# The pair products of a feature-interaction kernel read their first operand from a PSUM bank that ScalarE fills

**Trace summary.** The page is one execution under the profiler, slowest core; times in us unless marked ns, Lnnn a source line. Parts: engine busy times, 40 slices in busy tenths (PEclk is TensorE's granted clock), DMA queues, the critical chain, the costliest instruction groups (busy, mean ns, idle before and its releaser), DMA issues.

```text
span 774.9 us, 10207 instructions
## 1 busy us (share of the span) xinstructions
PE 709.2 (92%) x2612; PEld 485.6 (63%) x2612; DVE 575.0 (74%) x1364; ACT 436.0 (56%) x1524; POOL 485.6 (63%) x406
## 2 busy tenths in 40 slices
PE   0286899999999999999999999999999999999998
PEld 0244576767676767676655567776676767677544
DVE  2244798998999998999853355897999898998300
ACT  2023475767676767676722354766676767678201
POOL 5815568686868687878761256487878686455200
PEclk9988999999999999999999999999999999999999
DMA  5138221313131313131312011222232313100000
GB/s 191 38 100 298 56 70 25 100 25 100 25 100 25 101 25 102 24 101 24 102 28 69 0 42 17 68 48 78 48 78 47 79 47 79 43 1 1 0 1 0
DMA packets 58169, 46.59 MB, mean 60 GB/s; under 512 B 37910, under 2 KB 40560, under 8 KB 57856
## 3 DMA queue, kind: packets, MB, share of 16 engines
q1 hardware_dynamic: 52066, 41.14, 19.2%
q0 software_dynamic: 5632, 1.33, 2.1%
q10 hardware_dynamic: 414, 3.48, 1.2%
HBM read 8.95 MB, written 0.00 MB: 12 GB/s over the span
## 4 chain that ended last, share of the span: by engine, by line
PE 42%; POOL 19%; DMA 11%; SPq 10%; DVE 7%; issue 7%; ACT 3%; POOLq 0%; DVEq 0%; ACTq 0%
POOL rows_in L615 12%; PE ps_z L315 10%; PE ps_y L286 8%; PE ps_y L287 8%; PE ps_y L288 8%; POOL sums L640 7%; PE ps_x L271 4%; SPq L203 3%; DVE sums L428 3%; PE ps_tail L297 3%; DVE prod L449 2%; DMA x_t<-rows_in 2%; DMA rows_in<-table,idx 2%; DMA first<-x_t 2%; DMA x_t<-x_t 2%
## 5 line engine op out<-in xcount | busy, mean ns | idle before, releaser
L640 POOL TENSOR_TENSOR sums<-sums,scaled 128x512 f32<-128x512 f32 x224 | 289.0, 1293 | 188.3 <-ACT scaled L505 174.6
L428 DVE SCALAR_TENSOR_TENSOR sums<-ps_y,x_g,sums 128x128 f32<-128x128 f32 x1152 | 315.2, 339 | 69.8 <-PE ps_y L288 60.7
L286 PE MATMUL ps_y<-k_hi,x_hi 128*128 128x512 f32 x640 | 321.1, 502 | 1.5 <-DVE x_lo L453 1.5
L505 ACT ACTIVATE scaled<-ps_y,x_g 128x128 f32<-128x128 f32 x896 | 250.5, 392 | 100.3 <-PE ps_y L288 98.1
L287 PE MATMUL ps_y<-k_lo,x_hi 128*128 128x512 f32 x640 | 253.6, 396 | 0.0
L288 PE MATMUL ps_y<-k_hi,x_lo 128*128 128x512 f32 x640 | 253.1, 395 | 0.0
L505 ACT ACTIVATE sums<-ps_y,x_g 128x128 f32<-128x128 f32 x512 | 146.4, 372 | 141.6 <-PE ps_y L288 140.9
L615 POOL DMA_INDIRECT rows_in<-table,idx x176 | 195.7, 1112 | 43.0 <-issue 30.0
L449 DVE TENSOR_TENSOR prod<-second,first 120x512 f32<-120x512 f32 x112 | 128.8, 1150 | 53.3 <-DMA first<-x_t 45.2
L286 PEld LDWEIGHTS ps_y<-k_hi,x_hi 128*128 128x128 f32 x640 | 121.5, 190 | 63.8 <-issue 20.4
L287 PEld LDWEIGHTS ps_y<-k_lo,x_hi 128*128 128x128 f32 x640 | 121.7, 190 | 53.4 <-issue 28.3
(11 more groups left out here) (52 smaller groups left out, 115.7 us busy)
## 6 DMA issues: line engine op xcount, KB each, us to landing
second<-x_t SPq DMA_DIRECT2D x112, 240.0 KB, 3.6
first<-x_t SPq DMA_DIRECT2D x48, 80.0 KB
rows_in<-table,idx POOLq DMA_INDIRECT x176
gram<-k ACTq DMA_DIRECT2D x1, 2560.0 KB, 12.2
x_t<-x_t SPq DMA_DIRECT2D x32, 80.0 KB
k_sb<-k SPq DMA_DIRECT2D x1, 2560.0 KB
blocks<-x_g SPq DMA_DIRECT2D x128, 10.0 KB
x_t<-rows_in SPq DMA_DIRECT2D x32, 27.5 KB
```

Source lines behind the costliest of these rows:

```text
L286: pe.matmul(y[:], hi, k1_hi[:, ks], start=True, stop=False)
L428: dve.scalar_tensor_tensor(out=acc, in0=y, scalar=s, in1=acc, op0=ALU.mult, op1=ALU.add).then_inc(mac_done, 1)
L505: ins = act.activation(dst[:, i * H:(i + 1) * H], ps_y[q % YR][:, i * H:(i + 1) * H], ACT.Copy, scale=x0_g[:, g % GR * DG + j, n * MB + i: ...
L640: pool.tensor_tensor(dst, dst, scaled[:, add % SR, :], ALU.add).then_inc(pool_added, 1)
```

**Timings so far.**

| what | value |
|---|---|
| time, median of 3 runs | 776.3 us (775.84 to 778.0) |
| the profiled execution's own time, and its span | 776.81 us, 774.9 us |
| TensorE (PE) busy, share of the span | 709.2 us, 92% |
| VectorE (DVE) | 575.0 us, 74% |
| ScalarE (ACT) | 436.0 us, 56% |
| GpSimd (POOL) | 485.6 us, 63% |
| mean granted TensorE clock, as a share of full speed | 0.986 |
| products, line 449: 112 of them | 128.8 us busy, 1150 ns mean, 670 / 692 / 2349 ns least / median / most |
| idle time of VectorE ahead of them | 53.3 us, of which 45.2 us waiting for `first` |
| scaling activations, line 505 | 392 and 372 ns mean, four per bank |

**Reference program.**

```python
B, M, D = 512, 40, 16                 # batch, fields, embedding width
e = stack([tbl_f[ids[:, f]] for f in range(40)], axis=1)      # B x 40 x 16
x, outputs = e, []
for k in (k0, k1, k2):                # 128x40x40, 128x128x40, 128x128x40
    x = einsum('bhd,bmd,ohm->bod', x, e, k)
    outputs.append(sum(x, axis=-1))
h = concatenate([*outputs, dense_ctx], axis=1)                # B x 400
h = maximum(h @ W_top1 + b_top1, 0)
h = maximum(h @ W_top2 + b_top2, 0)
y = h @ W_top3                        # B x 1
```

**Modification.** During group g, after the scaling of bank 33 and ahead of that of bank 35, ScalarE copies `first` of group g+2 into the bank `ps_z` (`first_out`). It does so for the groups 2 to 8 and 11 to 15; groups 0, 1, 9 and 10 read `first` in SBUF as before. The products of the twelve groups read the bank. The load of the next group's `first` waits for the copy, no longer for the last product; the loads of `second` that stand ahead of it in SyncE's order keep their waits.

```diff
+FIRST_Q = 34
...
+IN_SBUF = (0, 1, TURN + 1, TURN + 2)
+IN_PSUM = tuple(L for L in range(G) if L not in IN_SBUF)
...
             def load_first(L):
-                if L:
+                if L and L - 1 in IN_PSUM:
+                    sp.wait_ge(first_copied, IN_PSUM.index(L - 1) + 1)
+                elif L:
                     sp.wait_ge(prod_ready, L * NPAIR)
...
             def product(L, t):
-                if t == 0:
+                if t == 0 and L in IN_PSUM:
+                    dve.wait_ge(first_copied, IN_PSUM.index(L) + 1)
+                elif t == 0:
                     dve.wait_ge(first_in, 16 * SH * (L + 1))
...
-                dve.tensor_tensor(prod[:, t % PR, :], second[:, t % SLOTS, :], first[:], ALU.mult).then_inc(prod_ready, 1)
+                dve.tensor_tensor(prod[:, t % PR, :], second[:, t % SLOTS, :],
+                                  ps_z[0:ROWS, :] if L in IN_PSUM else first[:], ALU.mult).then_inc(prod_ready, 1)
...
+            def first_out(L):
+                act.wait_ge(first_in, 16 * SH * (L + 1))
+                act.wait_ge(prod_ready, L * NPAIR)
+                if L == TURN + 3:
+                    act.wait_ge(y_ready, 1)
+                act.activation(ps_z[0:ROWS, :], first[:], ACT.Copy).then_inc(first_copied, 1)
...
                     if g + 1 < G and q == X1_HIGH_Q:
                         x1_high(g + 1)
+                    if g + 2 in IN_PSUM and q == FIRST_Q:
+                        first_out(g + 2)
```

More of the change, by code:

```diff
@@ L136, in build @@
         first_in = sem("first_in")
+        first_copied = sem("first_copied")
         second_in = [sem(f"second_in{i}") for i in range(SLOTS)]
```

**After the run.** The kernel now needs 11.8% more time.

The changed kernel takes 868.6 us (863.8 to 870.14, 4 runs) against 776.07 us before (774.4 to 778.0, 4 runs): a ratio of 1.118, 95% interval 1.113 to 1.124, slower by 92.5 us. The profiled execution took 870.0 us and has a span of 868.1 us, against 774.9 us before, which is 93.2 us more. The mean granted clock of TensorE fell from 0.986 to 0.929.

What follows compares the result with a forecast made beforehand. TensorE, busy 92% of the span, was taken to bound the kernel's middle. Per group 6.3 us late plus 0.4 us catching up less 0.7 us small waits gave 6.0 us, in 12 groups 72 us: 848 us; predicted 850, range 828 to 885.

Steps and rivals of the forecast that it cites:

- The main cause: ScalarE, between scaling banks 33 and 35: waits in order for group g+2's operand, so TensorE stops; slower, chance 0.95.
- The pause: TensorE ahead of the next group's bank 0: resumes at about 223.9 us, 6.3 us late, in each of 12 groups.
- catching up: After TensorE resumes: 0.4 us more per group goes while ScalarE catches up on bank 36.
- what the landing hangs on: Operand lands 17.3 us after group g+1's seventh product ends; with that product at 0.7 us, at 222.1 us.
- the clock: TensorE's granted clock around the pauses: the prediction has no term for it.
- The small waits: TensorE's small waits on VectorE: some 0.7 us per group vanish, taken off the loss.
- The products: VectorE, seven per group: about 0.7 us each with one operand in PSUM, against mean 1.15; gains little.

**Why the prediction was right, and where a step of it was not.**

**The main cause, and it was called.** ScalarE runs in order, and the copy put a wait for an operand of group g+2 between its scalings of banks 33 and 35 of group g. The operand lands only when group g+1 has begun, so bank 35 stays unread and TensorE stops ahead of the next group. The number that shows it: the kernel before with only this wait added, without the copy and without any PSUM operand, took 875.45 us against 775.34 us, which is the whole loss of the changed kernel (868.6 us) and 6.9 us more. The reverse shows it too: with the copy moved behind bank 4 of the next group, and every copy and every product in PSUM kept, the kernel took 764.1 us. By the Trainium skill, "PSUM — Partial Sum Buffer", section "Engine vs sequencer instructions", the queues of ScalarE, VectorE and GpSimd are strict FIFO; the trace agrees, with 88.3 us of ScalarE's waiting ahead of eleven copies while banks 35, 36 and 38 lay ready.

**The pause: forecast 6.3 us per group plus 0.4 us of catching up, measured 7.9 us.** Ten groups paused for 7.6 to 8.2 us, one for 3.6 us, and one not at all: ahead of its copy group 9, longer by the top layers, gave the operand time to land. That the sum came out close to the forecast, 82.4 us against 12 x 6.7 = 80 us, is luck: the pauses were longer than forecast and fewer. Of the catching up only about 0.1 us showed at full clock: from the start of bank 0 to that of bank 3 it was 2.76 us in the kernel with filled pauses, and 2.65 us in the kernel before (217.62 to 220.27).

**The step that failed: what the landing hangs on.** The prediction had the transfers start with the seventh product's end, and took 1.6 us off because that product gets shorter. They start with the last gather. GpSimd issues two gathers behind each of five additions and the eleventh behind the sixth; in the group of the changed kernel that was read, the scatter (the first of the transfers) went out 1.4 us after the last gather's issue had ended and 5.2 us after the seventh product's end. In the kernel's code the scatter waits for the gathers and for the products of an earlier group, not for this seventh product. The loads behind it do wait for that product, but it had ended at 206.40 us in the kernel before, and they were issued from 215.98 us on. So nothing came earlier: the operand landed 6.2 us after the time at which the next group's bank 0 would have started without the pause (389.23 - 383.02, where 383.02 is the last pass's start plus the 0.23 us from pass to pass). Before the change it was the same (223.74 - 217.62 = 6.1). And 6.2 + 0.60 for the copy + about 1.1 for bank 35 is the pause of 7.9 us. With eight gathers in place of eleven, which leaves the embeddings of each group's last rows stale, the same changed kernel took 792.4 us, and the scatter was issued before the seventh product ran. The two events that the prediction tied together, the seventh product's end and the scatter, stood 2.1 us apart in one stretch of the trace; the gather's issue that ended between them, at 207.19 us, is not in the prediction.

**The term left out: the clock.** The prediction took nothing for it. In a pause of 7.9 us the granted clock fell to half, 1.2 GHz, and it was still there when work began again, so banks 0 to 3 of the next group took 5.07 us from first to last start where 2.76 us do at 2.4 GHz. TensorE's busy time rose by 22.0 us. With ten of the pauses filled by matmuls without use the mean granted clock was 0.982, near the 0.986 of before, and the changed kernel took 851.1 us, 17.5 us less, though ScalarE waited as long as ever. The Trainium skill, "TensorE: Matmul & The Clock Gate", section "HAM oscillation — how this bites in real kernels", describes a loop in which every wait for data lets the clock fall and each next piece of work starts at half speed, at a cost of half the time spent so; the trace agrees in the main, with 2.3 of the 5.07 us lost; in the run with eight gathers the clock fell after nine of ten waits.

**The small waits.** Forecast: 0.7 us per group back, 8 us in all. Measured: the waits for VectorE's reductions fell from 16.5 to 3.4 us, 13.1 us. Together: 82.4 + 22.0 - 13.1 = 91.3 us, of the 93.2 us between the spans. The forecast was 80 - 8 = 72 us. Of the 19 us between the two, the clock made 22, the pauses 2, and the small waits gave back 5 more than forecast.

**The products.** They became short as forecast (about 0.7 us; measured 0.68, against a mean of 1.15 before), and that the gain is small was right: with the copy moved behind bank 4 of the next group the kernel is 1.5% faster than before. The Trainium skill, "SBUF — State Buffer", section "Who interferes with whom", says that a VectorE instruction with two SBUF inputs contends with a GpSimd instruction that reads SBUF and that one with at most one SBUF input, outside the 2-port modes, does not. The trace agrees: in the kernel before, the 46 of 112 products that took more than 0.8 us (up to 2.35 us) each overlap an addition of GpSimd, while the 84 products with one input in PSUM took 666 to 691 ns, though 35 of them overlap one.

**What to carry to other kernels.**

Before an instruction is put on an engine that runs in order, find when its operand lands and compare it with the engine's position at that place: an instruction of 0.6 us that stands ten banks too early, in twelve groups, cost 92 us, and moved to where the operand had landed it gave 11 us. When a transfer's start is traced back, look at every engine that feeds its wait; two events that stand near each other once are not yet cause and effect. And price a pause of TensorE that comes in each group with the half clock behind it, which was worth about a fifth of the loss here.

**What the runs showed of the hardware that was not expected.**

- The granted clock read 1.00 at 384 to 386 us, with TensorE idle since 383.2 us, 0.54 in the next two us and 0.50 until about 396 us, though work had resumed at 391.04. A pause of 2 us brought the half clock as well, in nine of ten cases with eight gathers, and it could fall only after work had resumed: TensorE resumed at 345.68 us, and the clock read 1.00 at 344 to 346 us, 0.61 at 346 to 348 and 0.53 at 348 to 350.
- The gathers are slower where the products read both operands from SBUF: the 176 issues on GpSimd took 1112 ns in the mean in the kernel before and 1118 ns with the wait alone (some of them 1.24 to 1.33 us), but 1029 ns in the changed kernel, where they took 0.92 to 1.00 us in the stretch read. Twelve groups have their operand in PSUM there.
